# Routing moved into the experts' block, and tiles written out with one place each in the loop

## What was changed

The `route` block and its barrier go; its VectorE work is split into `best`, `gate`, `place` and `tile_experts`, which are woven into the `experts` block around the shared expert. The shared expert runs in 16 steps of 256 tokens with three places in PSUM, TensorE's down products one step behind. For the second choice the routing stands in steps 6 to 8. GpSimd waits for POS of each choice ahead of its sends. The loop over tiles is written out: in each turn TensorE transposes tile i+2, makes the gate and up products of tile i and the down product of tile i-2; VectorE copies out tile i-3, multiplies tile i-1 and keeps tile i+2. Per-slot semaphores become counts. The sends, gives, tiles and arithmetic are the same in number. The diff, cut to its core; `place` and `tile_experts` hold the instructions of lines 1008 to 1040, and the matmuls left out of the new functions are those of the old loops at half the columns in the shared expert:

```diff
-def route(nc, sb, ps, sem, k, layer, choices):
...
+AHEAD, BEHIND = 2, 2
+PARTS = 2 * UNITS
+STAGES = 3
+SECOND_BEST, SECOND_COUNT, SECOND_PLACE = 6, 6, 8
...
+                pool.wait_ge(s_pos, c + 1)
                 for n in range(NT):
                     send(c, n)
...
             def give(c, i):
                 g = c * TILES + i
-                pool.wait_ge(s_og[i % FLOW], c * flow + i // FLOW + 2)
+                pool.wait_ge(s_og, g + 1)
...
+            def best(c):
...
+            def gate(c):
                 nc.vector.tensor_copy(ZS[c][:].bitcast(U32)[:, :, D], k.TID[:, 0:NT])
...
+                dve.wait_ge(s_sig, c + 1)
+                rlink(nc.vector.tensor_scalar(k.GATE[:, c], k.GATE[:, c], 0.5, 0.5, ALU.mult, ALU.add))
...
+            def place(c):
+                dve.wait_ge(s_cnt, c + 1)
+                dve.wait_ge(s_oh, c + 1)
...
+            def tile_experts(c):
...
+            def hidden(u):
+                dve.wait_ge(s_si, u + 1)
+                if u >= STAGES:
+                    dve.wait_ge(s_dn, u - STAGES + 1)
+                nc.vector.tensor_tensor(HS[:, u % STAGES], SS[:, u % STAGES],
+                                        stage(u, 512, 1024).rearrange("p (c t) -> p c t", c=2), ALU.mult).then_inc(s_h, 1)
+            def accumulated(u):
+                dve.wait_ge(s_dn, u + 1)
+                nc.vector.scalar_tensor_tensor(
+                    ACC[:, 2 * u:2 * u + 2, :], X[:, 2 * u:2 * u + 2, :], 2.0 if layer == 0 else 1.0,
+                    stage(u, 0, 256).rearrange("p (t d) -> p t d", d=D), ALU.mult, ALU.add).then_inc(s_acc, 1)
+            best(0)
+            gate(0)
+            scaled(0, 0)
+            hidden(0)
+            place(0)
+            tile_experts(0)
+            for u in range(1, PARTS):
+                accumulated(u - 1)
+                hidden(u)
+                if u < chunks:
+                    scaled(0, u)
+                if choices > 1 and u == SECOND_BEST:
+                    best(1)
+                if choices > 1 and u == SECOND_PLACE:
+                    gate(1)
+                    place(1)
+                    tile_experts(1)
+                if choices > 1 and u >= SECOND_PLACE:
+                    scaled(1, u - SECOND_PLACE)
+            accumulated(PARTS - 1)
...
+            def rows_kept(g):
+                p = g % FLOW
+                dve.wait_ge(s_xt, g + 1)
+                nc.vector.tensor_copy(ID[:, g:g + 1], XG[:].bitcast(U32)[:, p, D:D + 1])
+                nc.vector.tensor_copy(XGT[:, p], bank(p, 0, P)).then_inc(s_xc, 1)
+            def products(g):
+                p = g % FLOW
+                dve.wait_ge(e_si, g + 1)
+                nc.vector.tensor_tensor(HG[:, p], SG[:, p], bank(p, FF, 2 * FF), ALU.mult).then_inc(e_h, 1)
+            def out_rows(g):
+                dve.wait_ge(e_dn, g + 1)
+                if g < RING:
+                    dve.wait_ge(s_in[0], 16 * NT)
+                else:
+                    dve.wait_ge(s_st[g % RING], 16 * (g // RING))
+                nc.vector.tensor_copy(OG[:, g % RING, 0:D], bank(g % FLOW, 2 * P, 3 * P)).then_inc(s_og, 1)
+            def first_choice(n):
+                if n == 0:
+                    dve.wait_ge(s_first, 32)
+                nc.vector.tensor_tensor(rows4(ACC, n), rows4(ACC, n), rows4(ZS[1], n), ALU.add).then_inc(s_sum, 1)
+            for g in range(AHEAD):
+                rows_kept(g)
+            for i in range(tiles + BEHIND + 1):
+                if i > BEHIND:
+                    out_rows(i - BEHIND - 1)
+                if 0 < i <= tiles:
+                    products(i - 1)
+                if i + AHEAD < tiles:
+                    rows_kept(i + AHEAD)
+                if choices > 1 and tiles - chunks <= i < tiles:
+                    first_choice(i - tiles + chunks)
...
+            for g in range(-KEPT_W, tiles):
+                if g >= 0:
+                    act.wait_ge(e_gu, g + 1)
+                    nc.scalar.activation(SG[:, g % FLOW], bank(g % FLOW, 0, FF), ACT.Silu).then_inc(e_si, 1)
+                ahead = g + KEPT_W
+                if ahead % TILES == 0 and ahead < tiles:
+                    act.wait_ge(s_tex, ahead // TILES + 1)
+                if ahead % FLOW == 0 and ahead < tiles:
+                    which = experts_of(ahead // TILES, ahead % TILES // FLOW)
+                if ahead < tiles:
+                    weights(ahead % FLOW, which)
...
+            def gate_up(u):
+                if u >= STAGES:
+                    pe.wait_ge(s_acc, u - STAGES + 1)
+                for i in range(4):
+                    last = nc.tensor.matmul(stage(u, T * i, T * i + T), W1[:, NE, i * P:i * P + P],
+                                            k.XNT[:, T * u:T * u + T], start=True, stop=True)
+                last.then_inc(s_gu, 1)
+            def down(u):
+                pe.wait_ge(s_h, u + 1)
...
+            def count(c):
+                pe.wait_ge(s_oh, c + 1)
+                oh = OH[c][:].rearrange("p e n -> p (e n)")
+                nc.tensor.matmul(counts(c, 0, 256), k.c("ahead"), oh, start=True, stop=True)
+                nc.tensor.matmul(counts(c, 256, 512), k.c("ones"), oh, start=True, stop=True).then_inc(s_cnt, 1)
+            for u in range(PARTS):
+                gate_up(u)
+                if u == 0:
+                    count(0)
+                if u >= 1:
+                    down(u - 1)
+                if choices > 1 and u == SECOND_COUNT + 1:
+                    count(1)
+            down(PARTS - 1)
+            pe.wait_ge(s_acc, PARTS)
+            def turned(g):
+                p = g % FLOW
+                pe.wait_ge(s_ld[p], 16 * (g // FLOW + 1))
+                if g >= FLOW:
+                    pe.wait_ge(s_og, g - FLOW + 1)
+                nc.tensor.transpose(bank(p, 0, P), XG[:, p, 0:D], k.c("ident")).then_inc(s_xt, 1)
+            def expert_gate_up(g):
...
+            def expert_down(g, which):
+                p = g % FLOW
+                pe.wait_ge(e_h, g + 1)
...
+            for g in range(AHEAD):
+                turned(g)
+            for i in range(tiles + BEHIND):
+                if i + AHEAD < tiles:
+                    turned(i + AHEAD)
+                if i < tiles:
+                    expert_gate_up(i)
+                if i % TILES == 0 and i < tiles:
+                    pe.wait_ge(s_tex, i // TILES + 1)
+                if i >= BEHIND:
+                    g = i - BEHIND
+                    if g % FLOW == 0:
+                        digits = nc.tensor.value_load(k.TEX[0:1, g // TILES, g % TILES // FLOW:g % TILES // FLOW + 1],
+                                                      min_val=0, max_val=NE ** FLOW - 1)
+                        which = [(digits >> (3 * p)) & (NE - 1) for p in range(FLOW)]
+                    expert_down(g, which)
...
-                staged(nc, f"route{layer}", lambda sb, sem: route(nc, sb, ps, sem, k, layer, choices), sems)
-                released(nc, sems)
-                sems = []
```

More of the change, by code:

```diff
@@ L1080, in experts @@
     WC = sb("WC", [P, KEPT_W, 2 * FF])
-    SS = sb("SS", [P, SLOTS, 2, 512])
-    HS = sb("HS", [P, SLOTS, 2, 512])
+    SS = sb("SS", [P, STAGES, 2, T])
+    HS = sb("HS", [P, STAGES, 2, T])
+    OH = [sb(f"OH{c}", [P, NE, NT]) for c in range(choices)]
+    EQ = sb("EQ", [P, NE, NT])
+    MX = [sb(f"MXR{c}", [P, NT]) for c in range(choices)]
+    FI = sb("FI", [P, NT])
+    CI = sb("CI", [P, NE, NT])
+    ENDS, NTL, START, OFF = (sb(n, [P, NE]) for n in ("ENDS", "NTL", "START", "OFF"))
+    POS1 = sb("POS1", [P, NT])
+    TE = sb("TE", [1, TILES, NE - 1])
+    TEF = sb("TEF", [1, TILES])
+    TED = sb("TED", [1, TILES // FLOW])
     BN = sb("BN", [P, SLOTS, FLOW, 6])
@@ L1086, in experts @@
     NB = sb("NB", [P, SLOTS, FLOW])
-    slots, turns = range(SLOTS), UNITS // SLOTS
     flow, last_c = TILES // FLOW, choices - 1
+    tiles = choices * TILES
     chunks = NT // 4
-    s_gu, s_si, s_h, s_dn, s_acc = ([sem(f"shared_{n}{p}") for p in slots] for n in (
-        "gate_up", "silu", "h", "down", "accumulated"))
+    s_gu, s_si, s_h, s_dn, s_acc = (sem(f"shared_{n}") for n in ("gate_up", "silu", "h", "down", "accumulated"))
+    s_mx, s_sig, s_oh, s_cnt, s_pos, s_tex = (sem(n) for n in (
+        "best_logit", "gate_tanh", "experts_marked", "counted", "placed", "tile_experts"))
+    s_rlink = sem("route_links")
     s_z = [sem(f"rows_scaled{c}") for c in range(choices)]
     s_in = [sem(f"rows_sorted{c}") for c in range(choices)]
-    s_ld, s_xt, s_xc, e_gu, e_si, e_h, e_dn, s_og = ([sem(f"{n}{p}") for p in range(FLOW)] for n in (
-        "rows_in", "rows_turned", "rows_kept", "e_gate_up", "e_silu", "e_h", "e_down", "e_out"))
-    s_wc = sem("weights_kept")
+    s_ld = [sem(f"rows_in{p}") for p in range(FLOW)]
+    s_xt, s_xc, e_gu, e_si, e_h, e_dn, s_og, s_wc = (sem(n) for n in (
+        "rows_turned", "rows_kept", "e_gate_up", "e_silu", "e_h", "e_down", "e_out", "weights_kept"))
```

(189 more changed lines are left out.)

## What the kernel has to compute

```python
# layer 0: top 1 of 8 experts; layer 1: top 2 of 8
logits = x @ router                       # 4096 x 8
e, gate = top_k(logits), sigmoid(best logits)
for each chosen expert: z = x * gate; y += (silu(z @ w_in[e]) * (z @ w_up[e])) @ w_out[e]   # 128 -> 256 -> 128
y += (silu(x @ sh_in) * (x @ sh_up)) @ sh_out      # the shared expert, all tokens
out = layernorm(residual + y)
```

## Where the time went without the edit

| what | us |
| --- | --- |
| kernel, median of 3 runs (lowest to highest) | 1122.13 (1121.44 to 1122.66) |
| the profiled execution | 1123.67 |
| its span in the trace | 1121.9 |
| TensorE matmuls busy | 878.9 (78%) |
| VectorE busy | 724.6 (65%) |
| ScalarE busy | 508.7 (45%) |
| GpSimd busy | 480.2 (43%) |

### Its profile

The page is one execution under the profiler, slowest core; times in us unless marked ns, Lnnn a source line. Parts: engine busy times, 40 slices in busy tenths (PEclk is TensorE's granted clock), DMA queues, the critical chain, the costliest instruction groups (busy, mean ns, idle before and its releaser), DMA issues. The chain is left out here.

```text
span 1121.9 us, 25343 instructions
## 1 busy us (share of the span) xinstructions
PE 878.9 (78%) x8664; PEld 691.3 (62%) x8665; DVE 724.6 (65%) x1923; ACT 508.7 (45%) x1052; POOL 480.2 (43%) x665
## 2 busy tenths in 40 slices
PE   1679999999985778991557888888887678999930
PEld 0667888878864745991335555555555535999930
DVE  6358998889974544664476677777751455566635
ACT  0345544455431123561643566666664123466514
POOL 3102221122222065464434676667521057777763
PEclk9689999999985589996675999999997579999975
DMA  8060000000000011223344322323100012343515
GB/s 288 0 284 1 1 0 0 0 0 0 0 0 0 1 49 57 73 76 96 51 145 98 60 47 51 54 60 56 36 4 1 0 37 68 90 109 92 165 50 145
DMA packets 62379, 65.89 MB, mean 59 GB/s; under 512 B 12160, under 2 KB 54016, under 8 KB 61248
## 3 DMA queue, kind: packets, MB, share of 16 engines
q1 hardware_dynamic: 49504, 44.59, 14.9%
q0 software_dynamic: 12800, 20.31, 6.5%
HBM read 27.61 MB, written 24.23 MB: 46 GB/s over the span
## 5 line engine op out<-in xcount | busy, mean ns | idle before, releaser
L1687 DVE TENSOR_REDUCE attention_MXA<-ps 128x4 f32<-128x1024 f32 x128 | 154.9, 1222 | 58.0 <-PE ps L1841 57.6
L1754 ACT ACTIVATE XNT<-ps 128x512 f32<-128x512 f32 x256 | 140.9, 596 | 82.2 <-PE ps L1844 80.7
L1158 POOL DMA_INDIRECT by_token<-experts_ZS,experts_ID x120 | 115.9, 966 | 61.4 <-issue 34.5
L1152 POOL DMA_INDIRECT sorted<-experts_ZS,POS x96 | 95.0, 990 | 105.6 <-DVE experts_ZS L1182 79.1
L1518 POOL DMA_DIRECT2D ROWS<-QK x184 | 103.6, 566 | 45.7 <-POOLq L1380 18.6
L1832 PE MATMUL ps<-ROWS 50*128 50x256 bf16 x512 | 107.0, 289 | 17.0 <-PEq L1380 11.7
L1325 PE MATMUL ps<-experts_XGT,experts_WC 128*128 128x128 f32 x960 | 112.7, 279 | 0.0
L1325 PEld LDWEIGHTS ps<-experts_XGT,experts_WC 128*128 128x128 f32 x960 | 109.9, 194 | 1.0
L1836 PE MATMUL ps<-ROWS 53*128 53x256 bf16 x512 | 102.9, 279 | 0.8 <-ACT XNT L1754 0.5
L1841 PE MATMUL ps<-SI,DL 64*128 64x64 bf16 x1024 | 99.1, 196 | 0.0
L1844 PE MATMUL ps<-SI,DL 64*128 64x64 bf16 x1024 | 95.2, 192 | 0.0
(11 more groups left out here) (297 smaller groups left out, 2138.5 us busy)
## 6 DMA issues: line engine op xcount, KB each, us to landing
sorted<-Z SPq DMA_DIRECT2D x3, 2580.0 KB, 15.2
experts_XG<-sorted SPq DMA_DIRECT2D x120, 64.5 KB
ROWS<-QK SPq DMA_DIRECT2D x200, 32.0 KB
ROWS<-QK POOLq DMA_DIRECT2D x184, 32.0 KB, 3.4
W<-w SPq DMA_DIRECT2D x2, 2304.0 KB, 9.6
experts_ZS<-by_token SPq DMA_DIRECT2D x8, 512.0 KB, 6.7
WD<-wd SPq DMA_DIRECT2D x2, 1152.0 KB, 13.2
out<-X SPq DMA_DIRECT2D x4, 512.0 KB, 3.2
```

The source lines that it names most:

```text
L1152: nc.gpsimd.indirect_dma_start(out=xs[c], out_offset=bass.IndirectOffsetOnAxis(ap=k.POS[:, c, n:n + 1], axis=0), in_=ZS[c][:, n], in_offse ...
L1158: nc.gpsimd.indirect_dma_start(out=ys[c], out_offset=bass.IndirectOffsetOnAxis(ap=ID[:, g:g + 1], axis=0), in_=OG[:, g % RING, 0:D], in_of ...
L1687: nc.vector.tensor_reduce(MX[:, p].rearrange("p t (b a) -> p b t a", b=2)[:, :, :, m], ps[:, 1024 * (m % 2):1024 * (m % 2) + 1024].rearran ...
L1754: nc.scalar.activation(PR[:, h // 4 % 2, other % 4], bank(1, h), ACT.Exp, scale=BASE[other % 2]).then_inc(s_ex, 1)
```

## Forecast, written ahead of the run

The prediction took GpSimd's queue, not TensorE, to bound layer 1. Its terms, 10.5 us there and 7 + 5 - 4 for layer 0's start, end and single-tile waits, sum to 18.5 us less: 1103 us, between 1094 and 1113.

## On the chip

New time over old: 0.9769, so faster.

The changed kernel takes 1095.97 us (median of 4 runs, 1093.88 to 1097.64) against 1121.79 us before (4 runs): a ratio of 0.9769, 95% interval 0.975 to 0.9787, or 25.8 us less. The profiled execution took 1093.88 us, its span is 1092.1 us.

The account below looks back on a forecast made before the run.

Parts of the forecast that it names:

- Layer 1 is bound by GpSimd's queue, and only its first send counts: Layer 1: 144 indirect DMAs at 1.28 us each set the bound; an earlier first send saves about 10.5 us.
- The tiles of layer 0 begin about 7 us earlier: Layer 0, start of tiles: about 3 us from routing, and tiles some 6 us after the last send's start, not 9.8.
- A give after every tile saves 5 us at the end: Layer 0, end of tiles: gives keep pace one tile at a time, 1.28 us against 1.47, saving some 5 us.
- Tiles that wait singly on copies and register loads cost 4 us: Loop over tiles: 4 us set against the gains for tiles that now wait singly on copies and register loads.
- The way named to a slower kernel: Both layers' tiles: 2.1 us each, layer 0 loses 25 against 12 won, TensorE overtakes GpSimd in layer 1; about 1145 us.

## Review

### Why the prediction held, and which of its terms were mis-sized

The main cause of the 25.8 us: routing no longer stands ahead of the experts. In layer 1 this starts GpSimd's queue of 144 indirect DMAs 10.6 us earlier, and that queue sets the end. In layer 0 the tiles start 10.5 us earlier, because the sends (the scatters by expert) and the shared expert both end sooner, and the loop with one tile at a time keeps most of that gain and ends 5.2 us sooner after TensorE's last product. What the 16 finer steps of the shared expert add to the 10.5 us no run separates from routing's place.

- **Layer 1 is bound by GpSimd's queue, and only its first send counts.** The prediction said so, and put 10.5 us on it. The first send came 11.28 us after routing's start instead of 21.91, the queue took 183.4 us after as before, and the stretch lost 11.0 us. That the queue is the bound is shown: with one of the two matmuls of each down product left out TensorE ended 20.3 us ahead of the last give (the last scatter back to the order of tokens) instead of 8.2, and the stretch moved by only 0.6 us. That the order of routing is the lever is shown too: with both choices routed ahead of the sends the first send came 8.7 us later and the stretch grew by 8.4 us. The new loop over tiles put alone into the kernel before left the stretch at 239.3 us against 239.4.
- **The tiles of layer 0 begin about 7 us earlier.** This term was too small; it measured 10.5 us. The last send moved by 5.0 us and not 3: the first send came 3.1 us earlier, and the sends also ran closer (39.4 us from first to last start instead of 41.3). The first transposes followed the last send by 4.3 us, not the 6 forecast: the shared expert had ended by then, 51.1 us after VectorE's second copy of the logits instead of 62.5, and only the rows' load was waited for.
- **A give after every tile saves 5 us at the end.** It measured 5.2 us: the last give starts 1.4 us after TensorE's last product instead of 6.6. With the old order of tiles back in the changed kernel it was 6.6 again, and with the new loop alone in the kernel before it was 1.4.
- **Tiles that wait singly on copies and register loads cost 4 us.** Too large, and the waits were not most of it. The gives of layer 0 follow each other by 1.45 us, so a tile takes less than the 1.47 us of the old loop. Where the new loop stood alone in the kernel before, at a granted clock of 1.00 from the first transposes on, the 40 tiles took 59.5 us, only 0.6 more than the 58.9 of the old loop. In the changed kernel they took 61.5, and there they begin at the lower of TensorE's two clocks, 1.2 GHz (granted 0.50 in the first 4.6 us and 1.00 behind). So, by difference, about 2 of the 2.6 us go with the slow start. The old order suffers more from the early start: in the changed kernel its first group of eight took 16.8 us instead of 11.9, partly at the lower clock, and layer 0 gained only 5.2 us of the 12.9.
- **The way named to a slower kernel, each tile a round trip through ScalarE and VectorE at 2.1 us,** did not occur: a tile of layer 0 took 1.45 us, and TensorE is busy in 121.9 of 127 us of layer 1's tiles, with down products running two tiles behind. The 1145 us named for it is not worked out: 25 us lost less 12 won makes 13 in layer 0, and layer 1's share has no figure.

The forecast of 18.5 us less is 7 us short of the measured 25.8, and 1095.97 us lies only 2 us inside the lower end of the stated 1094 to 1113. The two touched stretches explain 23.9, 5.4 more than forecast: 4.9 of that is layer 0 (8 forecast, 12.9 measured). The other 1.9 us lie in code that was not touched. The two traces differ by more there: the attention stretch took 332.7 us against 337.9, and 333.1 to 335.0 in four other versions of the kernel. But the two profiled executions, 1093.88 and 1123.67 us, lie 4 us further apart than the medians, so most of these 5.2 us is likely scatter from execution to execution. One place is the stretch's first microseconds. In the table by stage, before:

```profile
548.60:549.60 1.00, 1.00 (x2) 0.40 (x2) 0.00 (x0) 0.00 (x0) 0.00 (x0) 0.50 1.67 197
549.60:550.60 1.00, 1.00 (x4) 0.57 (x3) 0.00 (x0) 0.33 (x1) 0.00 (x0) 0.54 2.21 262
550.60:552.60 2.00, 2.00 (x14) 1.52 (x13) 1.49 (x3) 0.99 (x3) 0.00 (x0) 1.00 0.00 0
```

and after:

```profile
531.00:535.00 4.00, 3.92 (x11) 2.68 (x12) 0.36 (x2) 1.19 (x2) 3.94 (x1) 0.50 0.89 131
535.00:536.00 1.00, 1.00 (x4) 0.47 (x4) 0.00 (x0) 0.02 (x1) 0.00 (x0) 0.94 2.82 328
```

The third number from the right is the granted clock. TensorE had been idle for over 30 us in both, and got its full clock 5.9 us after its first transposes there before, 4.0 us after; in the four other versions it was 2.9 to 4.5 us. A second place lies between VectorE's first two additions into the attention's output (tile attention_WXA), 18.2 us before and 15.8 after. In the kernel before the granted clock fell to 0.57 for 4 us there; with only the new loop over tiles, and the same attention code, it stayed at 1.00 and the step took 16.7 us. Both speak for chance and not for the change, but with one trace of each kernel that is not shown, nor where the other microseconds went.

### What to carry to other kernels

An engine that is busy for nearly all of a stretch need not bound it: look for the queue that issues without a gap from its first to its last instruction, and ask what stands ahead of the first. Then move everything that the first issue does not need behind it. A stage that starts earlier meets what it used to find ready (loads, the clock), so a loop that needs one tile to start keeps more of the gain than one that needs eight.

### What the runs showed of the hardware

An indirect DMA of 128 rows costs GpSimd 0.96 us and 0.30 us to the next, and the other engines' load hardly shows in the sum: in six kernels the 144 of layer 1 took 182.7 to 184.7 us from the first start to the last. Single ones do stretch: beside VectorE's 0.68 us additions of 128x512 at the end of layer 1 some took 1.05 to 1.15 us in the changed kernel and 1.25 to 1.30 in the kernel before. And TensorE began layer 0's tiles, after 4.1 us without work, at half its clock, 1.2 GHz, for the next 4.6 us; in the kernel before, after 3.2 us, its clock stood at 1.00 there (449.6 to 458). The length of that one pause does not decide it: with the old order of tiles back in the changed kernel TensorE paused for only 1.1 and 1.4 us ahead of its first transposes and 0.3 us twice between them, and its clock fell all the same, from 1.00 until 442 us to 0.50 from 443 to 448. The changed kernel:

```profile
438.40:443.00 4.60, 4.46 (x19) 3.88 (x20) 1.74 (x9) 0.90 (x2) 0.00 (x0) 0.50 0.60 130
443.00:500.00 57.00, 56.34 (x503) 55.96 (x502) 33.62 (x151) 33.64 (x74) 36.39 (x38) 1.00 0.27 78
```

These are rows of its table by stage.
